# Three fp32r passes for the expert down product of a perceiver layer, with the down weights split on GpSimd

## The chip, the cores and the metric

One Trainium2 chip, one of its cores. The metric is the device time of one execution in microseconds (us), as the median of several runs. PE is TensorE, DVE is VectorE, ACT is ScalarE, POOL is GpSimd, SP is SyncE; a core has one of each, and they meet at semaphores.

## The reference

```
x = x + xattn(layernorm(x), ctx)        # 128 latent tokens, 2048 keys, 16 heads of 128
x = x + gated_block(layernorm(x))       # 256 -> 2*512 -> 256
# the part that the change touches: E = 16 experts, H = 256, I = 224, top 4
logits = einsum('bsh,eh->bse', x, router_w) + expert_bias
scores = softmax(logits); top_w, top_idx = top_k(scores, 4); top_w /= sum(top_w)
g = einsum('bsh,khe->bske', x, gate_proj)
u = einsum('bsh,khe->bske', x, up_proj)
act = silu(g) * u
out = einsum('bske,keh->bskh', act, down_proj)
x = x + sum(out[top_idx] * top_w)
```

Here x is the layernorm of the stream; all data are fp32. The kernel computes all 16 experts for all 128 tokens and scales each expert's activations with the token's routing weight, which is zero where the expert isn't among the four.

## The kernel before

It is written engine by engine: each of `block.sync`, `block.gpsimd`, `block.tensor`, `block.scalar` and `block.vector` issues its instructions in the order of the source, and every dependence is a semaphore written by hand. An instruction that waits holds all that stands behind it on its engine. The stages are attention (keys, scores, exponentials, up to about 188 us), the gated block (to about 203 us), routing and the experts (to the end).

fp32 products of the attention and the gate/up stage are made of three fp32r passes: an operand is copied to a `_hi` tile of type fp32r, the rest (operand minus `_hi`) goes to a `_lo` tile, and PE adds hi*hi, hi*lo and lo*hi in PSUM (`halves_product`). The down product is not: it is one fp32 matmul for each chunk, which the compiler makes two instructions (L821).

The experts' work for expert e:

- ACT copies the gate and up weights, 128x896, to `gu_hi` (L937, `gate_up_high`), up to WS = 5 experts ahead. DVE makes `gu_lo` from them (L1236, `gate_up_low`); both of its inputs lie in SBUF.
- PE, `gate_up(e)` (L792 to L794): six passes, 448 columns each, into one of four banks.
- ACT: silu of the gate half to `silu_g` (L1027). DVE: `acts` = silu_g * routing weight * up half, read from PSUM (L1364).
- PE, `turn_acts(e)` (L813): the activations of all experts stand side by side in `acts`, 16*224 = 28 chunks of 128; `chunks(e)` names those that end with expert e: one where e is 0, 4, 8 or 12, else two. Each is transposed into `a_bank`. ACT copies them out to `actT` (L1021).
- PE, `down(e)` (L821): each chunk's `actT` times its 128x256 rows of `dww`, all 28 adding up in `d_bank`.

PE's loop runs gate_up(e), turn_acts(e-2), down(e-3). DVE's runs acts(e), then `gu_lo` of expert e+3 where e is at least 2 (expert 4's behind acts(0)). ACT's runs actT(e-2), silu(e), gu_hi(e+5). When the last down product is done, DVE forms `x3` (L1376), and SP stores it.

GpSimd adds up softmax terms in the attention (L476, `p_sum`, each addition waiting for the one before), then does three inverse roots for layernorms (L345) and last scales `x2` (L504), which waits for the gated block. The down weights are loaded in two transfers issued at about 170 us.

Of the kernel before, what the change touches and what calls it, by code (L numbers as in the profile page):

```python
# [22 lines left out]
F32 = mybir.dt.float32  # L23
F32R = mybir.dt.float32r
I32 = mybir.dt.int32
ALU = mybir.AluOpType
# [3 lines left out]
P = 128  # L30
# [3 lines left out]
def perceiver_layer(nc, x, ctx, Wq, Wk, Wv, Wo, gq, gk, gamma, beta, W_in, W_out, dt, router_w,  # L34
                    expert_bias, gate_proj, up_proj, down_proj, out):
    T, DM = x.shape[1], x.shape[2]
# [8 lines left out]
    E, I = gate_proj.shape[0], gate_proj.shape[2]  # L45
# [6 lines left out]
    TL = 2  # L52
    AR = 8
    QUAD = 4
    EC = E * I // P
# [22 lines left out]
    def at(name, shape, kb, dtype=F32):  # L78
        return nc.alloc_sbuf_tensor_at(name, shape, dtype, offset=base + int(kb * KB))
# [45 lines left out]
    dww = at("dww", [P, EC, DM], 64)  # L125
# [16 lines left out]
    acts = at("acts", [T, AR * I], 117)  # L142
    xmT_hi = at("xmT_hi", [P, DA, T], 43, F32R)
    xmT_lo = at("xmT_lo", [P, DA, T], 44, F32R)
    actT = at("actT", [P, 2, 2, T], 45)
    GU_AT = (16, 23, 164, 171, 178)
    gu_hi = [at(f"gu_hi{i}", [P, DA, 2 * I], kb, F32R) for i, kb in enumerate(GU_AT)]
    gu_lo = [at(f"gu_lo{i}", [P, DA, 2 * I], kb + 3.5, F32R) for i, kb in enumerate(GU_AT)]
# [84 lines left out]
    gu_bank, a_bank, d_bank, l_bank = bank[1:1 + GU], bank[5:7], bank[7], bank[0]  # L233
# [29 lines left out]
    def chunks(e):  # L263

        q = e // QUAD * QUAD
        return range(q * I // P + (e - q) * I // P, q * I // P + (e - q + 1) * I // P)

    FIRST_OF = {lo: n for n, (lo, hi) in enumerate(EXPERTS)}

    def sem(name):  # L270
# [8 lines left out]
    ld_dw = sem("ld_dw")  # L279
# [13 lines left out]
    xT_out_a, xT_out_v, s1_ready, xh_ready, xl_ready, gh_ready, gl_ready, actT_ready = map(sem, (  # L293
        "xT_out_a", "xT_out_v", "s1_ready", "xh_ready", "xl_ready", "gh_ready", "gl_ready", "actT_ready"))
    xT_turned, pr_done, clip_done, sig_done, oo_ready, mo_done, x2_ready = map(sem, (
        "xT_turned", "pr_done", "clip_done", "sig_done", "oo_ready", "mo_done", "x2_ready"))
    dt_neg, dt_exp, lg_done, lg_max, lg_exp = map(sem, ("dt_neg", "dt_exp", "lg_done", "lg_max", "lg_exp"))
    gu_done, silu_done, act_ready, at_done, dn_done, x3_ready, stored = map(sem, (
        "gu_done", "silu_done", "act_ready", "at_done", "dn_done", "x3_ready", "stored"))
    dve_seq, gg_ready, rq_ready, guess_ready = map(sem, ("dve_seq", "gg_ready", "rq_ready", "guess_ready"))  # L300
# [17 lines left out]
    with block:  # L318
# [128 lines left out]
        @block.gpsimd  # L447
        def _(pool):
            pool.memset(ident[:, :], 0.0).then_inc(ident_made, 1)
            pool.wait_ge(ident_made, 1)  # L450
            pool.affine_select(out=ident[:, :], in_=ident[:, :], compare_op=ALU.not_equal, fill=1.0, base=0,
                               pattern=[[-1, P]], channel_multiplier=1).then_inc(ident_made, 1)
            pool.memset(mhalf[:, :], -0.5).then_inc(mhalf_made, 1)
            pool.memset(ones[:, :], 1.0).then_inc(ones_made, 1)
            inv_root(pool, 0, 0)
            newton(pool, rq[:, :], qsq[:, :], ta[:, 0:H], 0, rq_ready)

            def norms(g):
                mean_squares(pool, g)
                pool.wait_ge(kv_ready, g + 1)  # L460
                key_norms(pool, g)
                pool.wait_ge(rk_ready, g + 1)

            def sums(g, t0, t1):

                acc, p = p_sum[g % 2], sT[g % 2]
                for t in range(t0, t1):
                    pool.wait_ge(p_ready, KT * g + t + 1)
                    if t == 0:
                        if g >= 2:  # L470
                            pool.wait_ge(sum_done, g - 1)
                        continue
                    if t > 1:
                        pool.wait_ge(p_seq, sum_steps[0])
                    sum_steps[0] += 1
                    ins = nc.gpsimd.tensor_tensor(out=acc[:, :], in0=p[:, 0, :] if t == 1 else acc[:, :], in1=p[:, t, :],  # L476
                                                  op=ALU.add)
                    ins.then_inc(p_seq, 1)
                if t1 == (KT if g < G - 1 else P_SUM):
                    pool.wait_ge(p_seq, sum_steps[0])  # L480
                    pool.memset(mark[:, :], 0.0).then_inc(p_summed, 1)

            sum_steps = [0]
            for g in range(3):
                norms(g)
                if g == 1:
                    pool.wait_ge(ld_gb, 64)
                    pool.tensor_scalar(out=gamma_c[:, :], in0=gamma_c[:, :], scalar1=(1.0 + EPS) ** -0.5, scalar2=0.0,
                                       op0=ALU.mult, op1=ALU.add).then_inc(gamma_ready, 1)
            sums(0, 0, KT)  # L490
            sums(1, 0, 6)
            norms(3)
            pool.wait_ge(k_done, G * KT)
            pool.memset(before[:, :, :], 1.0).then_inc(before_made, 1)
            pool.wait_ge(before_made, 1)
            pool.affine_select(out=before[:, :, :], in_=before[:, :, :], compare_op=ALU.is_gt, fill=0.0, base=0,
                               pattern=[[1, E], [-1, E]], channel_multiplier=0).then_inc(before_made, 1)
            sums(1, 6, KT)
            sums(2, 0, KT)
            sums(3, 0, P_SUM)  # L500
            inv_root(pool, 1, 1)
            inv_root(pool, 2, 0)
            inv_root(pool, 3, 0)
            pool.tensor_scalar(out=x2[:, :], in0=x2s[:, :], scalar1=float(DM), scalar2=0.0, op0=ALU.mult,  # L504
                               op1=ALU.add).then_inc(x2_ready, 1)


        @block.tensor
        def _(pe):
# [297 lines left out]
            def turn_acts(e):  # L807
                pe.wait_ge(act_ready, e + 1)
                if e >= 2:
                    pe.wait_ge(actT_ready, e - 1)  # L810
                for n, c in enumerate(chunks(e)):
                    c0 = P * c % (AR * I)
                    last = nc.tensor.transpose(a_bank[e % 2][:, T * n:T * n + T], acts[:, c0:c0 + P], ident[:, :])  # L813
                last.then_inc(at_done, 1)

            def down(e):
                pe.wait_ge(actT_ready, e + 1)
                if e == 0:
                    pe.wait_ge(ld_dw, 32)
                for n, c in enumerate(chunks(e)):  # L820
                    last = nc.tensor.matmul(d_bank[:, 0:DM], actT[:, e % 2, n, :], dww[:, c, :],  # L821
                                            start=(c == 0), stop=(c == EC - 1))
                last.then_inc(dn_done, 1)

            for e in range(E + TL + 1):
# [9 lines left out]
        def _(act):  # L835
# [22 lines left out]
            def flat(ap):  # L858
                return ap.rearrange("p a b -> p (a b)")
# [154 lines left out]
            for e in range(E + TL):  # L1014
                if e >= TL:
                    i = e - TL
                    act.wait_ge(at_done, i + 1)
                    if i >= 2:
                        act.wait_ge(dn_done, i - 1)
                    n = len(chunks(i))  # L1020
                    nc.scalar.activation(flat(actT[:, i % 2, 0:n, :]), a_bank[i % 2][:, 0:n * T],  # L1021
                                         ACT.Copy).then_inc(actT_ready, 1)
                if e < E:
                    act.wait_ge(gu_done, e + 1)
                    if e >= 2:
                        act.wait_ge(act_ready, e - 1)
                    nc.scalar.activation(silu_g[:, e % 2, :], gu_bank[e % GU][:, 0:I], ACT.Silu,  # L1027
                                         scale=rstd[:, 0:1]).then_inc(silu_done, 1)
                if e + WS < E:
                    gate_up_high(e + WS)  # L1030
# [3 lines left out]
        def _(dve):  # L1034
# [29 lines left out]
            def flat(ap):  # L1064
                return ap.rearrange("p a b -> p (a b)")
# [291 lines left out]
            link(nc.vector.scalar_tensor_tensor(out=top[:, :], in0=rank[:, :], scalar=float(TOP_K), in1=ex[:, :],  # L1357
                                                op0=ALU.is_lt, op1=ALU.mult))
            link(nc.vector.tensor_scalar(out=top_r[:, :], in0=top[:, :], scalar1=rstd[:, 0:1], scalar2=None, op0=ALU.mult))
            for e in range(E):  # L1360
                dve.wait_ge(silu_done, e + 1)
                if e > AR - 2:
                    dve.wait_ge(at_done, e - AR + 2)
                nc.vector.scalar_tensor_tensor(out=acts[:, e % AR * I:(e % AR + 1) * I], in0=silu_g[:, e % 2, :],  # L1364
                                               scalar=top_r[:, e:e + 1], in1=gu_bank[e % GU][:, I:2 * I],
                                               op0=ALU.mult, op1=ALU.mult).then_inc(act_ready, 1)
                if e == 0:
                    gate_up_low(EW + 2)
                if e == LL:
                    link(nc.vector.tensor_reduce(out=lstat[:, 2:3], in_=top[:, :], axis=AX.X, op=ALU.add))  # L1370
                    link(nc.vector.reciprocal(out=lstat[:, 3:4], in_=lstat[:, 2:3]))
                if LL <= e and e - LL + WS < E:
                    gate_up_low(e - LL + WS)
# [28 lines left out]
```

## Time and profile before

| | us |
|---|---|
| median of 3 runs | 243.7 (243.39 to 245.24) |
| the profiled execution, its own time | 244.19 |
| its span (first to last instruction) | 242.5 |
| PE busy | 231.6 |
| DVE busy | 180.9 |
| ACT busy | 175.8 |
| GpSimd busy | 99.8 |

A span is the stretch from the first to the last recorded instruction; the execution's own time lies 1.7 us above it. Busy time is the union of an engine's instructions; PE's matmuls overlap in the records, so the step from one start to the next says what one costs. Idle time is put down to the instruction that ended it. Many rows below give a start, a duration, an engine and a source line, then the output tile, the inputs and their shapes (partitions x columns).

### The profile page before, as it was taken

How to read it: one execution, taken by the hardware profiler on the slowest of the kernel's cores; microseconds unless marked ns; L12 is line 12 of the kernel's file. 1: busy time of each engine (PE TensorE's matmuls, PEld its weight loads, DVE VectorE, ACT ScalarE, POOL GpSimd, SP SyncE). 2: the span in 40 equal slices, each digit the busy share in tenths (PEclk: the TensorE clock that was granted, in tenths of full speed). 3: DMA queues.
4: the chain of work that ended last, by engine and by line, in shares of the span. 5: the costliest groups of instructions: out<-in, count | busy, mean ns of one | idle time of the engine just before them, and what ended most of it. 6: DMA issues, size and time to landing. Idle time of an engine off the chain costs nothing. (4 is left out here: it accounts for less than half of the span.)

```text
span 242.5 us, 3729 instructions
## 1 busy us (share of the span) xinstructions
PE 231.6 (96%) x1010; PEld 165.6 (68%) x1010; DVE 180.9 (75%) x331; ACT 175.8 (73%) x670; POOL 99.8 (41%) x150
## 2 busy tenths in 40 slices
PE   6989999999998999999999999999999888999995
PEld 5756768788886567656656757654366776888884
DVE  0855786699978798586887598798699578886631
ACT  3748998778896998869885766784674566977522
POOL 1000275045000489874648988668993102000000
PEclk9999999999999999999999999999999999999999
DMA  6999800000000000000490000035790930000000
GB/s 186 377 377 352 253 0 0 1 3 1 0 1 3 1 0 1 0 3 0 123 332 0 1 3 0 0 116 188 268 341 9 338 110 3 0 0 0 0 3 22
DMA packets 18724, 20.71 MB, mean 85 GB/s; under 512 B 2048, under 2 KB 17168, under 8 KB 18320
## 3 DMA queue, kind: packets, MB, share of 16 engines
q1 hardware_dynamic: 18560, 20.22, 25.0%
q10 hardware_dynamic: 144, 0.26, 0.3%
q8 instruction: 8, 0.13, 0.2%
q14 instruction: 12, 0.10, 0.1%
HBM read 20.35 MB, written 0.13 MB: 84 GB/s over the span
## 5 line engine op out<-in xcount | busy, mean ns | idle before, releaser
L476 POOL TENSOR_TENSOR p_sum<-p_sum,sT 128x512 f32<-128x512 f32 x50 | 66.4, 1328 | 15.1 <-ACT sT L919 8.9
L658 PE MATMUL bank<-sT,ctx_sb 128*128 128x512 f32 x128 | 57.9, 595 | 0.2 <-ACT sT L919 0.2
L959 ACT ACTIVATE bank<-bank 128x128 f32<-128x128 f32 x192 | 51.4, 270 | 6.8 <-PE bank L547 6.6
L1175 DVE TENSOR_TENSOR bank<-sT,bank 128x512 f32<-128x512 f32 x52 | 36.2, 695 | 9.2 <-ACT sT L905 7.6
L919 ACT ACTIVATE sT<-sT 128x1024 f32<-128x1024 f32 x31 | 33.1, 1072 | 11.2 <-DVE sT L1198 11.1
L658 PEld LDWEIGHTS bank<-sT,ctx_sb 128*128 128x128 f32 x128 | 23.5, 189 | 25.5 <-issue 21.0
L905 ACT ACTIVATE sT<-bank,rk 128x128 f32<-128x128 f32 x120 | 33.5, 383 | 7.4 <-PE bank L547 7.2
L1198 DVE TENSOR_TENSOR sT<-sT,bank 128x1024 f32<-128x1024 f32 x31 | 37.2, 1214 | 0.3 <-issue 0.3
L959 ACT ACTIVATION_READ_ACCUMULATOR bank<-bank 128x1 f32 x192 | 37.1, 193 | 0.0
L545 PE MATMUL bank<-u_hi,ctxT_hi 128*128 128x512 f32 x64 | 27.2, 425 | 1.6 <-DVE sT L1157 1.6
L545 PE MATMUL bank<-wk_hi,ctxT_hi 128*128 128x512 f32 x60 | 28.2, 470 | 0.0
L1157 DVE TENSOR_TENSOR sT<-bank,rk 128x512 f32<-128x512 f32 x34 | 23.2, 685 | 2.9 <-PE bank L547 2.9
L547 PE MATMUL bank<-u_hi,ctxT_lo 128*128 128x512 f32 x64 | 25.0, 391 | 0.0
L546 PE MATMUL bank<-u_lo,ctxT_hi 128*128 128x512 f32 x64 | 25.0, 391 | 0.0
L547 PE MATMUL bank<-wk_hi,ctxT_lo 128*128 128x512 f32 x60 | 23.6, 394 | 0.0
L546 PE MATMUL bank<-wk_lo,ctxT_hi 128*128 128x512 f32 x60 | 23.4, 391 | 0.0
L1236 DVE TENSOR_TENSOR gu_lo<-guw,gu_hi 128x896 fp32r<-128x896 f32 x16 | 17.4, 1085 | 2.2 <-ACT gu_hi L937 2.1
L1142 DVE BATCH_NORM_STATS2 bn<-bank 128x6 f32<-128x128 f32 x64 | 14.1, 284 | 4.0 <-PE bank L547 3.9
L545 PEld LDWEIGHTS bank<-u_hi,ctxT_hi 128*128 128x128 f32 x64 | 12.0, 188 | 6.2 <-DVE sT L1157 2.9
L937 ACT ACTIVATE gu_hi<-guw 128x896 fp32r<-128x896 f32 x16 | 15.2, 956 | 0.0
L1364 DVE SCALAR_TENSOR_TENSOR acts<-silu_g,top_r,bank 128x224 f32<-128x224 f32 x16 | 7.2, 448 | 10.4 <-ACT silu_g L1027 10.3
L821 PE MATMUL bank<-dww,actT 128*128 128x256 f32 x56 | 14.7, 383 | 0.0
(177 smaller groups left out, 378.8 us busy)
## 6 DMA issues: line engine op xcount, KB each, us to landing
dww<-in_L_ffn_down_proj SPq DMA_DIRECT2D x2, 1792.0 KB, 9.9
guw<-in_L_ffn_gate_proj SPq DMA_DIRECT2D x4, 672.0 KB, 6.0
guw<-in_L_ffn_up_proj SPq DMA_DIRECT2D x4, 672.0 KB, 7.3
wq_sb<-in_L_xattn_Wq SPq DMA_DIRECT2D x1, 2048.0 KB, 11.1
wo<-in_L_xattn_Wo SPq DMA_DIRECT2D x1, 2048.0 KB, 13.0
ctx_sb<-in_ctx SPq DMA_DIRECT2D x4, 256.0 KB, 4.9
wv<-in_L_xattn_Wv SPq DMA_DIRECT2D x1, 1024.0 KB, 8.5
w_in_sb<-in_L_attn_W_in SPq DMA_DIRECT2D x1, 1024.0 KB, 16.1
```

What stands on the lines that cost most here:

```text
L476: ins = nc.gpsimd.tensor_tensor(out=acc[:, :], in0=p[:, 0, :] if t == 1 else acc[:, :], in1=p[:, t, :], op=ALU.add)
L545: nc.tensor.matmul(dst, w_hi, m_hi, start=True, stop=False)
L546: nc.tensor.matmul(dst, w_hi, m_lo, start=False, stop=False)
L547: return nc.tensor.matmul(dst, w_lo, m_hi, start=False, stop=True)
L658: nc.tensor.matmul(c_home(g)[:, :], ctx_sb[:, kt, :], sT[g % 2][:, kt, :], start=(kt == 0), stop=(kt == KT - 1)).then_inc(c_done, 1)
L905: last = nc.scalar.activation(sT[g % 2][:, kt, T * j:T * j + T], s_bank[n % 3][:, T * j:T * j + T], ACT.Copy, scale=rk[:, g, j, kt:kt + 1])
L919: nc.scalar.activation(two, two, ACT.Exp).then_inc(p_ready, 2)
L959: last = nc.scalar.activation(kj, kj, ACT.Square, accum_out=ssq[:, g, j, t:t + 1])
L1157: nc.vector.tensor_tensor(out=sT[g % 2][:, kt, :].rearrange("p (h t) -> p h t", t=T), in0=s_bank[n % 3][:, :].rearrange("p (h t) -> p h t" ...
L1175: ins = nc.vector.tensor_tensor(out=m_all[:, :] if kt == KT - 1 else m_bank[:, :], in0=sT[g % 2][:, kt, :], in1=sT[g % 2][:, 0, :] if kt = ...
L1198: nc.vector.tensor_tensor(out=two, in0=two, in1=shift_home(g)[:, :].unsqueeze(1).to_broadcast([P, 2, GH * T]), op=ALU.subtract).then_inc(s ...
L1236: nc.vector.tensor_tensor(out=flat(gu_lo[e % WS][:, :, :]), in0=gu_loaded(e), in1=flat(gu_hi[e % WS][:, :, :]).bitcast(F32), op=ALU.subtra ...
```

## The change

The weights of the down product are split into `dw_hi` and `dw_lo` by GpSimd, in 14 pairs of chunks, behind everything else in its queue. `dw_hi` has four pair slots, so that pair n from the fourth on waits for the product that read pair n-4; `dw_lo` takes the place of the weights in SBUF. ACT's copy of the transposed activations now writes an fp32r tile, `actT_hi`; DVE subtracts it from PSUM to `actT_lo` (`acts_low`), at the head of its round. PE makes three passes of each chunk. What waited for `actT_ready` on PE waits for `atl_ready`, and down(e) for `dw_ready`, the count of pairs.

```diff
-    actT = at("actT", [P, 2, 2, T], 45)
+    actT_hi = at("actT_hi", [P, 2, 2, T], 45, F32R)
+    actT_lo = at("actT_lo", [P, 2, 2, T], 188, F32R)
+    DR = 4
+    dw_hi = at("dw_hi", [P, DR, 2, DM], 152, F32R)
+    dw_lo = at("dw_lo", [P, EC, DM], 64, F32R)
...
+    def expert_of(c):
+
+        return next(e for e in range(E) if c in chunks(e))
...
             pool.tensor_scalar(out=x2[:, :], in0=x2s[:, :], scalar1=float(DM), scalar2=0.0, op0=ALU.mult,
                                op1=ALU.add).then_inc(x2_ready, 1)
+            pool.wait_ge(ld_dw, 32)
+            for n in range(EC // 2):
+                if n >= DR:
+                    pool.wait_ge(dn_done, expert_of(2 * (n - DR) + 1) + 1)
+                pair = dww[:, 2 * n:2 * n + 2, :].rearrange("p a b -> p (a b)")
+                hi = dw_hi[:, n % DR, :, :].rearrange("p a b -> p (a b)")
+                pool.tensor_scalar(out=hi, in0=pair, scalar1=1.0, scalar2=0.0, op0=ALU.mult,
+                                   op1=ALU.add).then_inc(dw_hi_done, 1)
+                pool.wait_ge(dw_hi_done, n + 1)
+                pool.tensor_tensor(out=dw_lo[:, 2 * n:2 * n + 2, :].rearrange("p a b -> p (a b)"), in0=pair, in1=hi.bitcast(F32),
+                                   op=ALU.subtract).then_inc(dw_ready, 1)
...
             def turn_acts(e):
                 pe.wait_ge(act_ready, e + 1)
                 if e >= 2:
-                    pe.wait_ge(actT_ready, e - 1)
+                    pe.wait_ge(atl_ready, e - 1)
...
             def down(e):
-                pe.wait_ge(actT_ready, e + 1)
-                if e == 0:
-                    pe.wait_ge(ld_dw, 32)
+                pe.wait_ge(atl_ready, e + 1)
+                pe.wait_ge(dw_ready, chunks(e)[-1] // 2 + 1)
                 for n, c in enumerate(chunks(e)):
-                    last = nc.tensor.matmul(d_bank[:, 0:DM], actT[:, e % 2, n, :], dww[:, c, :],
-                                            start=(c == 0), stop=(c == EC - 1))
+                    last = halves_product(d_bank[:, 0:DM], (actT_hi[:, e % 2, n, :], actT_lo[:, e % 2, n, :]),
+                                          (dw_hi[:, c // 2 % DR, c % 2, :], dw_lo[:, c, :]), c == 0, c == EC - 1)
                 last.then_inc(dn_done, 1)
...
-                    nc.scalar.activation(flat(actT[:, i % 2, 0:n, :]), a_bank[i % 2][:, 0:n * T],
+                    nc.scalar.activation(flat(actT_hi[:, i % 2, 0:n, :]), a_bank[i % 2][:, 0:n * T],
                                          ACT.Copy).then_inc(actT_ready, 1)
...
-            for e in range(E):
+            def acts_low(i):
+                n = len(chunks(i))
+                dve.wait_ge(actT_ready, i + 1)
+                if i >= 2:
+                    dve.wait_ge(dn_done, i - 1)
+                nc.vector.tensor_tensor(out=flat(actT_lo[:, i % 2, 0:n, :]), in0=a_bank[i % 2][:, 0:n * T],
+                                        in1=flat(actT_hi[:, i % 2, 0:n, :]).bitcast(F32),
+                                        op=ALU.subtract).then_inc(atl_ready, 1)
+
+            for e in range(E + TL):
+                if e >= TL:
+                    acts_low(e - TL)
+                if e >= E:
+                    continue
```

GpSimd, the end of its program before (semaphores in brackets; `rstd` are the inverse roots, `x_89` is `x2`):

```order
L481 MEMSET mark 128x1 [waits p_seq]
L345 TENSOR_TENSOR rstd<-var,mhalf 128x1 [waits var_ready] x3
L504 TENSOR_SCALAR x_89<-x2s 128x256
L318 UNCONDITIONAL_BRANCH
```

And the same place of the change, up to its second and its last pair:

```order
L354 TENSOR_TENSOR rstd<-var,mhalf 128x1 [waits var_ready] x3
L513 TENSOR_SCALAR x_89<-x2s 128x256
L521 TENSOR_SCALAR dw_hi<-dww 128x512 [waits ld_dw]
L524 TENSOR_TENSOR dw_lo<-dww,dw_hi 128x512 [waits dw_hi_done]
L521 TENSOR_SCALAR dw_hi<-dww 128x512
L524 TENSOR_TENSOR dw_lo<-dww,dw_hi 128x512 [waits dw_hi_done]
...
L521 TENSOR_SCALAR dw_hi<-dww 128x512 [waits dn_done]
L524 TENSOR_TENSOR dw_lo<-dww,dw_hi 128x512 [waits dw_hi_done]
L327 UNCONDITIONAL_BRANCH
```

28 new rows stand behind the `x2` row, where the queue ended.

DVE, two rounds in the middle of the experts, before:

```order
L1364 SCALAR_TENSOR_TENSOR acts<-silu_g,top_r,bank 128x224 [waits silu_done]
L1236 TENSOR_TENSOR gu_lo_113<-guw_83,gu_hi_108 128x896 [waits gu_done,gh_ready]
L1364 SCALAR_TENSOR_TENSOR acts<-silu_g,top_r,bank 128x224 [waits silu_done]
L1236 TENSOR_TENSOR gu_lo_114<-guw_83,gu_hi_109 128x896 [waits gu_done,gh_ready]
L1364 SCALAR_TENSOR_TENSOR acts<-silu_g,top_r,bank 128x224 [waits silu_done]
```

The same rounds of the change (numbers behind tile names differ by the tiles that were added):

```order
L1384 TENSOR_TENSOR actT_lo<-bank,actT_hi 128x256 [waits dn_done,actT_ready]
L1396 SCALAR_TENSOR_TENSOR acts<-silu_g,top_r,bank 128x224 [waits silu_done]
L1255 TENSOR_TENSOR gu_lo_116<-guw_83,gu_hi_111 128x896 [waits gu_done,gh_ready]
L1384 TENSOR_TENSOR actT_lo<-bank,actT_hi 128x256 [waits dn_done,actT_ready]
L1396 SCALAR_TENSOR_TENSOR acts<-silu_g,top_r,bank 128x224 [waits silu_done]
L1255 TENSOR_TENSOR gu_lo_117<-guw_83,gu_hi_112 128x896 [waits gu_done,gh_ready]
```

One row is added to each round, ahead of `acts`, and with it a wait for ACT and, from the third on, for a down product.

PE, a down product and the start of the next gate/up product, before:

```order
L821 MATMUL bank<-dww,actT 128x256 [waits actT_ready]
L821 MATMUL bank<-dww,actT 128x256
L792 MATMUL bank<-gu_hi_109,xmT_hi 128x448 [waits act_ready,gl_ready]
```

And of the change:

```order
L812 MATMUL bank<-dw_hi,actT_hi 128x256 [waits dw_ready,atl_ready]
L813 MATMUL bank<-dw_lo,actT_hi 128x256
L814 MATMUL bank<-dw_hi,actT_lo 128x256
L812 MATMUL bank<-dw_hi,actT_hi 128x256
L813 MATMUL bank<-dw_lo,actT_hi 128x256
L814 MATMUL bank<-dw_hi,actT_lo 128x256
L812 MATMUL bank<-gu_hi_112,xmT_hi 128x448 [waits act_ready,gl_ready]
```

Six passes stand for two fp32 matmuls (four instructions on the chip), and the first of them waits for GpSimd's count; the gate/up product of the next expert stands behind it.

## Rows read from the trace of the kernel before

**Rows 1.** The page: its span, and busy time of PE.

```profile
span 242.5 us, 3729 instructions
PE 231.6 (96%) x1010; PEld 165.6 (68%) x1010; DVE 180.9 (75%) x331; ACT 175.8 (73%) x670; POOL 99.8 (41%) x150
```

**Rows 2.** Stretch of the experts: length, busy us and (instructions) by engine, clock, DMA.

```profile
207.80:239.80 32.00, 31.98 (x165) 27.72 (x163) 19.25 (x30) 19.55 (x42) 0.00 (x0) 1.00 0.00 1
```

**Rows 3.** Chain that ended last: start us, length us, engine, line.

```profile
220.74 0.86 PE bank L821 x4
...
230.29 0.20 PE bank L792
...
231.51 0.22 PE bank L813 x2
231.72 0.86 PE bank L821 x4
...
238.05 1.74 PE bank L821 x8
...
239.82 0.48 DVE x L1376
```

**Rows 4.** Timeline of PE, one-column products: start us, length us.

```profile
186.36 1.02 PE L676 MATMUL bank<-ones,p_odd 128*128 128x1 f32 x8
```

**Rows 5.** Groups by line, 196 to 242.5: count, busy us, mean ns, idle before.

```profile
L1027 ACT ACTIVATE silu_g<-bank,rstd 128x224 f32<-128x224 f32 x16 | 7.2, 448 | 0.0
...
L1334 DVE TENSOR_TENSOR xmT_lo<-bank,xmT_hi 128x256 fp32r<-128x256 f32 x1 | 0.4, 424 | 0.1
```

**Rows 6.** Timeline of DVE, routing and experts.

```profile
203.98 1.08 DVE L1236 TENSOR_TENSOR gu_lo<-guw,gu_hi 128x896 fp32r<-128x896 f32 x1
...
205.52 0.42 DVE L1350 TENSOR_TENSOR cmp_a<-lg 128x256 f32<-128x256 f32 x1
...
206.43 0.43 DVE L1353 SCALAR_TENSOR_TENSOR cmp_b<-cmp_a,cmp_b 128x256 f32<-128x256 f32 x1
...
212.02 0.44 DVE L1364 SCALAR_TENSOR_TENSOR acts<-silu_g,top_r,bank 128x224 f32<-128x224 f32 x1
212.38 1.08 DVE L1236 TENSOR_TENSOR gu_lo<-guw,gu_hi 128x896 fp32r<-128x896 f32 x1
...
213.38 0.44 DVE L1364 SCALAR_TENSOR_TENSOR acts<-silu_g,top_r,bank 128x224 f32<-128x224 f32 x1
...
230.58 1.08 DVE L1236 TENSOR_TENSOR gu_lo<-guw,gu_hi 128x896 fp32r<-128x896 f32 x1
```

**Rows 7.** Timeline of ACT, the last copy of transposed activations.

```profile
238.09 0.38 ACT L1021 ACTIVATE actT<-bank 128x256 f32<-128x256 f32 x1 [0.79 <-PE bank L813]
```

**Rows 8.** Timeline of GpSimd, its last instruction.

```profile
204.16 1.17 POOL L504 TENSOR_SCALAR x<-x2s 128x256 f32<-128x256 f32 x1
```

**Rows 9.** Timeline of GpSimd, single softmax additions.

```profile
171.16 1.28 POOL L476 TENSOR_TENSOR p_sum<-p_sum,sT 128x512 f32<-128x512 f32 x1
172.59 1.27 POOL L476 TENSOR_TENSOR p_sum<-p_sum,sT 128x512 f32<-128x512 f32 x1
174.00 2.14 POOL L476 TENSOR_TENSOR p_sum<-p_sum,sT 128x512 f32<-128x512 f32 x1
...
179.13 1.54 POOL L476 TENSOR_TENSOR p_sum<-p_sum,sT 128x512 f32<-128x512 f32 x1
```

**Rows 10.** Groups of GpSimd over the span, its tensor_scalar rows.

```profile
L431 POOL TENSOR_SCALAR ta<-ta 128x64 f32<-128x64 f32 x12 | 2.9, 243 | 1.1
...
L431 POOL TENSOR_SCALAR ta<-ta 128x16 f32<-128x16 f32 x3 | 0.6, 203 | 0.3
```

**Rows 11.** Timeline of DVE beside those softmax additions.

```profile
173.92 1.09 DVE L1236 TENSOR_TENSOR gu_lo<-guw,gu_hi 128x896 fp32r<-128x896 f32 x1 [2.13 <-ACT gu_hi L937]
...
180.59 0.68 DVE L1211 TENSOR_TENSOR p_odd<-sT,p_odd 128x512 f32<-128x512 f32 x1
181.37 1.57 DVE L1211 TENSOR_TENSOR p_odd<-sT,p_odd 128x512 f32<-128x512 f32 x1
```

More of the change, by code:

```diff
@@ L297, in perceiver_layer @@
     dt_neg, dt_exp, lg_done, lg_max, lg_exp = map(sem, ("dt_neg", "dt_exp", "lg_done", "lg_max", "lg_exp"))
+    dw_hi_done, dw_ready, atl_ready = map(sem, ("dw_hi_done", "dw_ready", "atl_ready"))
     gu_done, silu_done, act_ready, at_done, dn_done, x3_ready, stored = map(sem, (
```

## The prediction, on record before the changed kernel ran

> **What bounds the kernel now.** I read the page's busy shares first, then the chain of work that ended last, then a table of stretches, then single instructions of GpSimd (POOL) and VectorE (DVE). TensorE (PE) is busy 96% of the span [rows 1], and through the experts, 207.8 to 239.8 us, 31.98 of 32.00 us, at full granted clock, while GpSimd does nothing [rows 2]. The chain shows one expert's round on PE: six gate/up passes from 230.29 to 231.51, 0.20 us each, two transposes in 0.22, the down product of two chunks in 0.86 [rows 3]. So a chunk of the down product costs 0.43 us (two instructions), 28 chunks 12.0 us, and every hundredth saved there would be saved in the end, if nothing else came to bind. After PE's last product DVE's final row starts at 239.82 us; it takes 0.48 [rows 3], and the rest up to 242.5 is the store.
>
> **What the change removes and adds on PE.** Removed: 2 fp32 instructions for each of 28 chunks. Added: 3 fp32r passes of 256 columns. No row has that shape. From above it is bounded by the 448-column fp32r pass, 0.20 us; from below by a transposed 128-column block, 0.11 us [rows 3], and by the one-column products, 8 in 1.02 us, thus at most 0.13 with a weight load each [rows 4]. In proportion to columns 0.20 gives 0.12, which I take: 0.36 a chunk in place of 0.43, so 28 x 0.07 = 2.0 us less on PE (2.8 less to 5.0 more at the ends). That is all that the change can give, 0.8%.
>
> **What it adds on DVE.** 16 low halves of the activations: 12 of 256 columns and 4 of 128. The same operation at 256 columns took 0.42 us [rows 5], so about 6.2 us in all. A DVE round was 0.36 (start of an `acts` row to the next) plus 1.00 (start of `gu_lo` to the next), 1.36 back to back [rows 6]; it becomes 1.8 against PE's 2.1. It fits, as long as `gu_lo` doesn't wait. In each round the low half waits for ScalarE's high half, and `acts` stands behind it; but ScalarE's silu, which `acts` needs anyway, comes after that high half too (0.45 beside 0.42 [rows 5]), so this costs nothing. Only in the tail is the cover short: transposes end, ScalarE 0.38 [rows 7], DVE 0.42 and hand-overs against the 0.7 that remain of the product before, about 0.3 us more.
>
> **What it adds on GpSimd, where I see the cost.** 14 pairs of chunks, each a copy to fp32r (tensor_scalar) and a subtraction (tensor_tensor), both 128x512, after everything else in the queue. The last of that, the `x2` row, ended at 204.16 + 1.17 = 205.33 us [rows 8]. The 36 us of idle time ahead of the end look ample.
> - Subtraction: 1.28 us where undisturbed, 1.43 from start to start when each waits for the one before on its own engine [rows 9]. The new one waits so for its copy, so 0.15 for that wait.
> - Copy: 0.203 us at 16 columns and 0.243 at 64 [rows 10], a slope of 0.83 ns a column, which gives 0.62 us at 512. The only large one, 256 columns, took 1.17 us and would give 2.33. But it ran beside DVE's `gu_lo` of 203.98 to 205.06 [rows 6, 8] and ended 0.27 us after it, near what 256 columns need by the slope (0.21): it looks held, not slow. I take 0.62; the bounds are 0.62 and 2.33, with a subtraction's 1.28 between. fp32r output has no row on GpSimd.
> - A pair: 0.62 + 0.15 + 1.28 = 2.05 us, 14 pairs 28.7. Alone, GpSimd would be done at 234.0 us, before it is needed.
>
> Then the holds. The additions of the softmax sums are 1.28 us each except where DVE runs an instruction with both inputs in SBUF: 2.14 beside `gu_lo` (173.92, 1.09 us), and 1.54 at 179.13, with the 0.68 row of `p_odd` at its end [rows 9, 11]. It goes both ways: a `p_odd` addition asked for at 181.37, in the middle of one of GpSimd's, took 1.57 instead of 0.68 [rows 11]. DVE rows with one input in PSUM run on beside it. The Trainium skill states this as a rule (GPSIMD Engine Reference, section 1, Specifications): the SBUF interfaces are shared with VectorE, in contention with DVE instructions that have two SBUF inputs; the trace agrees, by 2.14 against 1.28. [...]
>
> Inside the experts DVE has still 12 `gu_lo` rows to run (experts 4 to 15), all while GpSimd has its pairs to do. Each costs GpSimd 2.14 - 1.28 = 0.86 us, or, by the smaller case, 1.54 - 1.28 = 0.26 for a 0.68 row, and 0.26 + (1.09 - 0.68) = 0.67 for this one. I take 0.8: 12 x 0.8 = 9.6. Three routing rows with two SBUF inputs at 205.52 to 206.86 [rows 6] cost about 0.2 each, 0.6. `acts` and the new low half read one input from PSUM and cost nothing.
>
> **The sum.** GpSimd ends its last pair at 205.33 + 28.7 + 9.6 + 0.6 = 244.2 us. The last expert's two chunks (26, 27) are that pair (its product began at 238.05 + 0.87 = 238.92 before): six passes, 0.72, and the hand-overs, so DVE's last row starts at about 245.0 in place of 239.82. That is 5.2 us later; everything behind is unchanged. PE's 2.0 us vanish in its waits, since it stands at `dw_ready` with all the gate/up work queued behind it; ScalarE and DVE wait with it. The low halves are early and cost nothing then. The loss starts late: pair k is ready near 206 + 3.1k, and down product 5 (5 pairs, 221.5) was begun at 220.74 before [rows 3], so the first third runs nearly as now. Routing is delayed by up to 2 us, too, as its three rows alternate with GpSimd's first ones; that shifts PE but not GpSimd, so it is covered by what follows. The four slots of `dw_hi` don't bind, for pair n needs a product that lies about two experts back.
> The profiled execution took 244.19 us, so 249.4; it lay 0.5 above the median 243.7, so the forecast is 248.9 us, 2.1% slower. Its own range, holds of 0.65 to 1.0 and a copy up to 0.75, is 247 to 253.
>
> **The rivals.**
> 1. *PE still bounds* (not slower). The holds cost GpSimd little, since a `gu_lo` often falls into its 0.15 us gaps. For it speaks that a 0.68 row cost only 0.26; against it that the 1.09 row cost 0.86. PE would begin its last product at 238.92 - 2.0 + 0.3 = 237.2, and up to 1 later for the routing; so it decides where the pairs end by about 237.5, thus with holds below (237.5 - 234.6) / 12 = 0.24. Then the time is 243.7 - 2.0 + 0.3, up to 1 more for the routing: 242 to 243. With holds of 0.3 to 0.45 the loss is partly hidden, 243 to 245. 0.17 together.
> 2. *The copy is slow.* At a subtraction's price, 1.28, 14 x 0.66 = 9.2 us more: 258. At 2.33 it would be 273. For it: the 1.17 row. Against it: the slope, and the hold that explains the row. 0.13.
> 3. *DVE becomes the bound*: each `gu_lo` waits for a whole subtraction. A round is then 0.42 + 0.36 + 1.00 + 1.28 = 3.1 us for 11 rounds, from 210.3 to 244 at the last `gu_lo`; before, that row began at 230.58 [rows 6] and PE's end lay 9.2 us behind it, much of that PE's queue; I estimate that 4 would be left once DVE is the one waited for: PE's end 248, 8 us later than now, so 252. For it: the 1.57 row. Against: a wait is 0.4 to 0.6 on average, for a row can come anywhere in GpSimd's 2.05. 0.1.
> 4. *fp32r passes of 256 columns cost 0.20*: 5.0 us more on PE, 2.5 a round, still under GpSimd's. The time stays near 249.5; it is inside my forecast.
> Forecast 0.60.
>
> **How the numbers follow.** About 1% is what a measurement here can tell from no change. Slower by over 1% (above 246.1): forecast, rivals 2 and 3, 0.83, less 0.02 for the forecast's own low edge. Within 1% (241.3 to 246.1): most of rival 1 and that edge, 0.15. Faster: 0.04, where fp32r passes take 0.11 and nothing holds. The range 244 to 257 leaves out the clean half of rival 1 and the slow end of rival 2, some 0.2.
>
> **What would show it.** GpSimd busy without a gap from 205.3 to about 244; subtractions of 1.28 beside some of 2.1; copies of 0.62, some 1.5. PE waiting ahead of the down products for GpSimd from about expert 6, none of note for `acts`. Down passes at 0.12 us. `gu_lo` rows of 1.09 to 2.3. Wrong, if copies without DVE beside them are over 0.8, if PE never waits, or if DVE has no idle time in the rounds.

## The result and the profile after

The changed kernel takes 248.95 us, median of 4 executions (248.78 to 249.63); the kernel before, beside it, 243.58 (4 executions). The ratio is 1.0215, 95% interval 1.0192 to 1.0239. The profiled execution took 248.87 us, span 247.1.

The page of the changed kernel: span, busy times, clock, and three groups of its fifth part (beside [rows 1]):

```profile
span 247.1 us, 3858 instructions
PE 233.2 (94%) x1038; PEld 167.2 (68%) x1038; DVE 194.9 (79%) x347; ACT 176.1 (71%) x670; POOL 134.8 (55%) x178
...
PEclk9999999999999999999999999999999999799999
...
L1255 DVE TENSOR_TENSOR gu_lo<-guw,gu_hi 128x896 fp32r<-128x896 f32 x16 | 24.9, 1559 | 2.2 <-ACT gu_hi L956 2.1
...
L524 POOL TENSOR_TENSOR dw_lo<-dww,dw_hi 128x512 fp32r<-128x512 f32 x14 | 19.8, 1416 | 1.2
...
L521 POOL TENSOR_SCALAR dw_hi<-dww 128x512 fp32r<-128x512 f32 x14 | 15.5, 1110 | 2.5 <-PE bank L814 2.4
```

GpSimd has 35 us of new work, and `gu_lo`, 1.08 us where undisturbed, has a mean of 1.56; one slice of the clock row is at 7. The table of stretches (length; busy time of PE, PEld, DVE, ACT, POOL; clock), which answers to [rows 2]:

```profile
207.50:210.00 2.50, 0.20 (x2) 0.00 (x0) 2.36 (x6) 1.63 (x3) 2.33 (x4) 1.00 0.00 0
210.00:213.00 3.00, 2.92 (x10) 2.56 (x10) 2.96 (x7) 1.45 (x3) 2.92 (x3) 0.50 0.00 0
...
220.00:228.00 8.00, 7.74 (x49) 7.02 (x49) 8.00 (x10) 5.64 (x11) 7.83 (x6) 1.00 0.00 0
228.00:236.00 8.00, 7.43 (x47) 6.43 (x46) 8.00 (x13) 3.22 (x9) 7.75 (x6) 1.00 0.01 2
```

Before, PE had no idle time through the experts. Now it does nothing for 2.4 us from 207.7 on and then runs at a granted clock of 0.50 (1.2 GHz) for 3 us; and from 220 to 236 us it is DVE that has no idle time at all, with GpSimd at 97%. The chain of the changed kernel (start, length), where [rows 3] had nothing but PE up to DVE's last row:

```profile
234.74 0.41 DVE actT_lo L1384
235.15 0.35 DVE acts L1396
235.50 0.62 DVE gu_lo L1255
236.12 0.32 issue
...
236.46 1.08 issue
237.54 0.42 DVE actT_lo L1384
238.00 0.39 PE bank L812
```

PE's product waits for `actT_lo`, which stands in DVE's queue behind `gu_lo`; the "issue" steps lie inside that `gu_lo` row. DVE's timeline, routing and the last `gu_lo` (beside [rows 6]):

```profile
204.93 0.67 DVE L1369 TENSOR_TENSOR cmp_a<-lg 128x256 f32<-128x256 f32 x1
205.63 1.41 DVE L1370 SCALAR_TENSOR_TENSOR cmp_b<-cmp_a,before 128x256 f32<-128x256 f32 x1
207.07 0.72 DVE L1372 SCALAR_TENSOR_TENSOR cmp_b<-cmp_a,cmp_b 128x256 f32<-128x256 f32 x1
...
208.28 0.67 DVE L1376 SCALAR_TENSOR_TENSOR top<-rank,ex 128x16 f32<-128x16 f32 x1
208.99 0.55 DVE L1378 TENSOR_SCALAR top_r<-top,rstd 128x16 f32<-128x16 f32 x1
209.57 0.45 DVE L1396 SCALAR_TENSOR_TENSOR acts<-silu_g,top_r,bank 128x224 f32<-128x224 f32 x1
...
235.42 2.19 DVE L1255 TENSOR_TENSOR gu_lo<-guw,gu_hi 128x896 fp32r<-128x896 f32 x1
...
244.51 0.48 DVE L1408 SCALAR_TENSOR_TENSOR x<-bank,lstat,x 128x256 f32<-128x256 f32 x1 [1.07 <-PE bank L814]
```

GpSimd's timeline, first pair, a copy that took longer, a slot's wait and the last subtraction, which ended at 243.36:

```profile
204.71 0.61 POOL L521 TENSOR_SCALAR dw_hi<-dww 128x512 fp32r<-128x512 f32 x1
205.41 1.35 POOL L524 TENSOR_TENSOR dw_lo<-dww,dw_hi 128x512 fp32r<-128x512 f32 x1
...
210.82 1.47 POOL L521 TENSOR_SCALAR dw_hi<-dww 128x512 fp32r<-128x512 f32 x1
...
216.05 0.71 POOL L521 TENSOR_SCALAR dw_hi<-dww 128x512 fp32r<-128x512 f32 x1 [2.40 <-PE bank L814]
...
242.08 1.28 POOL L524 TENSOR_TENSOR dw_lo<-dww,dw_hi 128x512 fp32r<-128x512 f32 x1
```

And the waits from 200 us on (total, times, longest). None of PE's is for GpSimd; a wait for two semaphores is put down to the one that came last:

```profile
PEld bank L812 <- DVE actT_lo L1384: 3.7, 7, 0.7
...
PEld bank L833 <- DVE acts L1396: 2.7, 1, 2.7
POOL dw_hi L521 <- PE bank L814: 2.4, 1, 2.4
...
PE bank L812 <- DVE actT_lo L1384: 1.8, 6, 0.4
```

To set runs side by side I use one stretch of the profiled executions, "the stage": from the start of GpSimd's last `rstd` row to the start of DVE's last `x` row. Before 36.18 us, after 41.45.

### The profile page after: what moved, and what is told of

Read it like the earlier page. It is cut to its first block and busy times, and to the rows that moved or that the text cites. A ratio compares the mean times of both kernels' runs of the same rounds, so it can differ in the third digit from the quotient of the medians.

```text
span 247.1 us, 3858 instructions
## 1 busy us (share of the span) xinstructions
PE 233.2 (94%) x1038; PEld 167.2 (68%) x1038; DVE 194.9 (79%) x347; ACT 176.1 (71%) x670; POOL 134.8 (55%) x178
## 5 line engine op out<-in xcount | busy, mean ns | idle before, releaser
L1255 DVE TENSOR_TENSOR gu_lo<-guw,gu_hi 128x896 fp32r<-128x896 f32 x16 | 24.9, 1559 | 2.2 <-ACT gu_hi L956 2.1
L524 POOL TENSOR_TENSOR dw_lo<-dww,dw_hi 128x512 fp32r<-128x512 f32 x14 | 19.8, 1416 | 1.2
L1040 ACT ACTIVATE actT_hi<-bank 128x256 fp32r<-128x256 f32 (+1 forms) x16 | 5.7, 358 | 15.9 <-PE bank L833 15.9
L521 POOL TENSOR_SCALAR dw_hi<-dww 128x512 fp32r<-128x512 f32 x14 | 15.5, 1110 | 2.5 <-PE bank L814 2.4
L354 POOL TENSOR_TENSOR rstd<-var,mhalf 128x1 f32<-128x1 f32 x4 | 2.2, 553 | 26.9 <-DVE var L1076 26.9
```

What stands on the lines that cost most here:

```text
L1255: nc.vector.tensor_tensor(out=flat(gu_lo[e % WS][:, :, :]), in0=gu_loaded(e), in1=flat(gu_hi[e % WS][:, :, :]).bitcast(F32), op=ALU.subtra ...
```

## The experiments

Two explanations were open: the length of GpSimd's queue sets the end, as the prediction has it, or DVE's rows, held by GpSimd, do. Each expectation below names a theory and a rival of its own. Diffs are against the changed kernel unless said.

**No split in the experts, first try.**

One pair is split ahead of the second layernorm's root and read by every down product; the loop over the pairs is gone.

```diff
+            pair = dww[:, 0:2, :].rearrange("p a b -> p (a b)")
...
-            for n in range(EC // 2):
-                if n >= DR:
...
-                pe.wait_ge(dw_ready, chunks(e)[-1] // 2 + 1)
+                pe.wait_ge(dw_ready, 1)
```

> The change with only one pair of chunks split by GpSimd, at about 185 us and so ahead of the experts; all 28 down products read that pair, so the sums are of wrong weights but every instruction of PE, ACT and DVE is that of the change. Theory (the shared SBUF access of GpSimd's split and of DVE rows with two SBUF inputs costs the time): gu_lo back at 1.09 us each, routing as short as before, no slow clock, PE without waits in the rounds; 243.6 - 2.0 + 0.3 = 241.9 us. Rival (DVE is over-full by its own 16 added rows, 6.2 us): DVE busy all through the rounds still, PE waits for actT_lo, 246 or more.

246.06 us (244.57 to 247.46), ratio 1.0107 (1.0052 to 1.0162). The time alone would fit the rival, but `gu_lo` was back at 1.08 us and DVE stood idle for ACT for 5.6 us of the experts, so DVE was not over-full. The early pair itself had held a `p_odd` addition of the attention (1.57 us against 0.69), and three of four executions ran at a mean clock of 0.992, so the run did not measure what it was made for. The next one has no pair at all.

**No split at all.** All down products read one stand-in tile, `dw_x`, that GpSimd rounds from x at the very start of the kernel; the down weights are left out.

```diff
+            pool.tensor_scalar(out=dw_x[:, :], in0=x_sb[:, :], scalar1=1.0, scalar2=0.0, op0=ALU.mult,
+                               op1=ALU.add).then_inc(dw_ready, 1)
...
-            for n in range(EC // 2):
-                if n >= DR:
...
-                                          (dw_hi[:, c // 2 % DR, c % 2, :], dw_lo[:, c, :]), c == 0, c == EC - 1)
+                                          (dw_x[:, :], dw_x[:, :]), c == 0, c == EC - 1)
```

> The change without GpSimd's split; the down products read one stand-in tile that GpSimd rounds from x at the start of the kernel (so the sums are of wrong weights). This does what the first such run meant to do, without two GpSimd rows beside the last softmax additions. Its expert stage (first inverse root of the last layernorm to DVE's last row) was 35.9 us against 36.2 before. Theory: nothing else differs, 243.56 - 0.3 = 243.2. Rival (the added DVE rows cost more in other executions, where the clock falls): 244.5 to 246.

243.60 us (11 executions), ratio 1.0005 (0.999 to 1.002). So all of the 5.4 us hangs on GpSimd's split; and, which I had not expected to this extent, the three passes gain nothing even with the split for free.

**The same without `actT_lo`**

```diff
-                pe.wait_ge(atl_ready, e + 1)
+                pe.wait_ge(actT_ready, e + 1)
...
-                    last = halves_product(d_bank[:, 0:DM], (actT_hi[:, e % 2, n, :], actT_lo[:, e % 2, n, :]),
+                    last = halves_product(d_bank[:, 0:DM], (actT_hi[:, e % 2, n, :], actT_hi[:, e % 2, n, :]),
```

> The same without DVE's actT_lo rows (the high half is read twice): only PE's three passes in place of two fp32 instructions are left of the change. At 0.12 us a pass, 28 x (0.43 - 0.36) = 2.0 us less than before: 241.5. If the passes gain nothing on the path: 243.5.

241.73 us, ratio 0.9921 (0.9907 to 0.9934). The passes alone give 1.95 us (243.68 beside it), where 2.0 was worked out; `actT_lo` takes 1.87 of it back. DVE's last row, with `actT_lo` (first fence) and without (second):

```profile
237.57 0.42 DVE L1377 TENSOR_TENSOR actT_lo<-bank,actT_hi 128x256 fp32r<-128x256 f32 x1 [1.00 <-ACT actT_hi L1033]
239.07 0.48 DVE L1401 SCALAR_TENSOR_TENSOR x<-bank,lstat,x 128x256 f32<-128x256 f32 x1 [1.07 <-PE bank L805]
```

```profile
237.08 0.48 DVE L1388 SCALAR_TENSOR_TENSOR x<-bank,lstat,x 128x256 f32<-128x256 f32 x1 [1.98 <-PE bank L805]
```

From the end of PE's last gate/up pass (234.78 and 233.64) to PE's end (239.04 and 237.05) it is 4.26 us against 3.41: 0.85 in the tail, where each transposed block now passes two engines. Another 0.8 lies in the first rounds after routing: three of PE's rounds take from 208.04 to 215.09 us with `actT_lo` and from 207.67 to 213.95 without (from gate/up pass to gate/up pass), and the nine behind them 18.31 in both runs. The last 0.2 is not in this stage of the two profiled executions, and no row places it. PE's wait for it in the run with `actT_lo` (total, times, longest):

```profile
PEld bank L803 <- DVE actT_lo L1377: 1.8, 4, 0.6
```

**`gu_lo` with one input in PSUM** (experts 4 to 15 subtract a PSUM bank in place of `gu_hi`; this changes their values and takes away one SBUF input).

```diff
+                    hi = l_bank[:, 0:2 * I].unsqueeze(1).to_broadcast([P, DA, 2 * I])
```

> The change, but the gu_lo subtractions of experts 4 to 15 take their second input from a PSUM bank (whose contents are not the high halves, so low halves are wrong); same count and size of instructions on every engine. Theory of the shared access: gu_lo 1.1 us each, copies on GpSimd 0.62, nothing held in the rounds; what remains is the longer routing (2.3 us) and the slow clock after it (about 1.5), so 243.6 - 2.0 + 0.3 + 3.8 = 245.7 us. Rival (GpSimd's own 28.7 us and DVE's own rows set the pace, without any holds): no change, 249.

246.56 us, ratio 1.0107 (1.0041 to 1.0173): two executions at 245.1 and 245.4 with a mean clock of 1.0, two at 247.7 with 0.993. `gu_lo` fell to 1.08 us each, and the median lies 2.4 us below that of the changed kernel. The two executions with the lower clock were 2.5 us longer than the other two.

**The split started behind routing.** One wait, `act_ready`, ahead of the first pair.

```diff
+            pool.wait_ge(act_ready, 1)
             for n in range(EC // 2):
```

> The change, with GpSimd's first copy waiting for the first expert's activations, so that routing runs with nothing beside it. Theory (the routing delay of 2.3 us and the slow clock after it are hidden, since GpSimd's 28.7 us and the holds by gu_lo set the end): GpSimd starts at 207.7 in place of 204.7, but has no routing holds and no wait for a slot, so it ends within 0.5 us of before, 248.5 to 249.5; granted clock 1.0 throughout. Rival (routing delay and slow clock are on the path): 248.95 - 2.3 - 1.5 = about 245.2.

250.82 us, ratio 1.0301 (1.0285 to 1.0317). The expectation, 248.5 to 249.5, was missed. Routing took as long as before and the clock stayed up, yet the time rose. Here GpSimd's queue is the bound: its pairs run from 208.85 to 246.10 (it was to start at 207.7), and PE's largest wait is for it:

```profile
PE bank L813 <- POOL dw_lo L525: 6.3, 9, 1.2
```

**Both of these**, the late start and the PSUM input, in one kernel.

> The change with both causes of holds taken away: GpSimd starts behind routing, and gu_lo of experts 4 to 15 reads its second input from PSUM (wrong low halves). GpSimd still does its 28 instructions, 28.7 us from 207.7 on, to 236.4 or a little later. Theory (only the shared SBUF access costs time): as without the split at all, 243.2. Rival (GpSimd's count of pairs paces PE even without holds): 245 or more.

243.65 us (10 executions), ratio 1.0003 (0.9988 to 1.0019). With 14 pairs split, but no hold between them and routing or `gu_lo`, the kernel is as fast as with no split. Its groups give the prices alone:

```profile
L525 POOL TENSOR_TENSOR dw_lo<-dww,dw_hi 128x512 fp32r<-128x512 f32 x14 | 18.1, 1293 | 1.2
L1259 DVE TENSOR_TENSOR gu_lo<-guw,bank 128x896 fp32r<-128x896 f32 x12 | 13.0, 1082 | 0.0
...
L522 POOL TENSOR_SCALAR dw_hi<-dww 128x512 fp32r<-128x512 f32 x14 | 8.7, 621 | 3.2 <-DVE acts L1403 3.1
```

The pairs run from 209.26 to 236.88 us, 1.97 each. In the run before, with real `gu_lo`, they took 37.25 - 27.6 = 9.65 us more, 0.80 for each of the 12 `gu_lo` rows.

**DVE relieved instead:** the changed kernel without `actT_lo`, by the edit shown above for the kernel with no split.

> The change without DVE's actT_lo rows: the pass of the low half reads the high half once more, so its share is wrong; PE's count is the same. Theory of a lockstep (gu_lo, copy and subtraction one after the other through the shared access, 2.8 us a pair, with actT_lo and acts beside the two of GpSimd): gu_lo only waits longer, 0 to 1 us less, about 248.3. Rival (DVE is the bound by the sum of its rows): 12 to 14 rounds shorter by 0.33 to 0.4 us each, about 244.5.

249.02 us, ratio 1.0216 (1.0169 to 1.0262): no change in the median, though the stage of the profiled execution is 0.7 us shorter, 40.76. GpSimd still ends at 243.08, and PE now waits for it:

```profile
PE bank L812 <- POOL dw_lo L524: 2.0, 2, 1.1
```

**The copies alone.** No subtraction; PE reads `dw_hi` twice.

```diff
-                pool.wait_ge(dw_hi_done, n + 1)
-                pool.tensor_tensor(out=dw_lo[:, 2 * n:2 * n + 2, :].rearrange("p a b -> p (a b)"), in0=pair, in1=hi.bitcast(F32),
-                                   op=ALU.subtract).then_inc(dw_ready, 1)
```

> The change with GpSimd's 14 copies and no subtractions (the product with the low half of the weights reads the high half, so it is wrong); same rows on PE, DVE and ACT. GpSimd's own work falls to 14 x 0.7 = 9.8 us, so its queue can't set the end. Only the holds of routing stay: if each of its rows waits up to 0.55 us for a copy, routing is 1 to 1.5 us longer: 244.6 to 245.1, and about 2 more where the clock falls. Rival (even single-input copies with all the waits hold DVE in the rounds): 247 or more.

243.60 us (10 executions), ratio 1.0005 (0.9988 to 1.0019): nothing lost against the kernel with no split, where 1 us or more was expected. From `lg` to `acts` it took 3.67 us (2.84 before), since the first four copies ran beside routing, but `gu_lo` had a mean of 1.16, within what DVE has room for.

**The kernel before, with a split that nobody reads**, started at once, and in a second run behind `acts(0)`. The diff is against the kernel before; the last line is the second run's and stands ahead of the loop.

```diff
+            for n in range(EC // 2):
+                if n > 0:
+                    pool.wait_ge(dw_lo_done, n)
...
+            pool.wait_ge(act_ready, 1)
```

> The kernel before, with GpSimd's 14 copies and 14 subtractions of the down weights added at the same place of its queue, into tiles that nobody reads and nobody waits for; PE keeps its fp32 down products. Theory of the shared access: routing is longer by 2.3 us, gu_lo rows take up to 2.2 us, DVE's round of 1.4 grows to 2.2 or 2.4 beside PE's 2.1; 246 to 248 us. Rival (the change loses because PE waits for GpSimd's count of pairs): 243.6, no change.

> The kernel before with GpSimd's split that nobody waits for, now started behind the first expert's activations. It was 247.8 with the start beside routing. Theory (there, most of the 4.2 us came from routing, 2.3 us longer, and the slow clock that followed; DVE's rounds of 1.4 us with a hold of about 0.8 stay near PE's 2.1): 244 to 244.8 and clock 1.0. Rival (the held gu_lo rows in the rounds cost PE the time): 246 or more.

At once: 247.81 us, ratio 1.0165 (1.0111 to 1.0218), stage 40.57: routing held as in the changed kernel (5.28 us from `lg` to `acts`), PE idle for 2.4 us up to 210.39, the granted clock at 0.50 from about 211.8 to 215.2. That is 4.4 us in the stage without one instruction that needs the split. Late: 247.70, ratio 1.0178, where 244 to 244.8 was expected. The reason is one that I overlooked: an execution ends with the last instruction of any engine, and DVE's `x` row is as early as before (stage 36.18), while GpSimd works on alone:

```profile
244.35 1.26 POOL L519 TENSOR_TENSOR dw_lo<-dww,dw_hi 128x512 fp32r<-128x512 f32 x1
...
239.31 0.48 DVE L1392 SCALAR_TENSOR_TENSOR x<-bank,lstat,x 128x256 f32<-128x256 f32 x1 [2.35 <-PE bank L837]
```

So held `gu_lo` rows cost the old rounds nothing (there DVE has room), and the whole 4.4 us of the first of the two came from routing (2.4 of it) and from what followed, of which the clock is what the rows show.

**Eight slots of `dw_hi`** in place of four.

```diff
-    DR = 4
+    DR = 8
```

> The change with eight slots for the high halves in place of four, so that GpSimd never waits for a down product to free one (in the change it waited 2.4 us ahead of its fifth copy). Nothing else differs. If GpSimd's queue sets the end: up to 2.4 us less, 246.6 to 247.5. If DVE's rounds with their held gu_lo set it as much (DVE's last actT_lo ended 0.1 us after GpSimd's last subtraction): no change, 249. Since leaving out actT_lo gave nothing, I take 247.5.

250.08 us, ratio 1.0264 (1.0244 to 1.0283): slower still, where 247.5 was expected. GpSimd's wait for a slot was gone, it was done at 242.93, and DVE's line became longer: its `gu_lo` rows of the experts went from 1.72 to 1.81 (its group in both kernels, the changed one first), the stage from 41.45 to 42.62. Two of the four executions had a mean clock of 1.0 and took 249.80 and 250.31 us, the other two 0.993 and 249.85 and 250.38: no cost of the clock's slow stretch shows here.

```profile
L1255 DVE TENSOR_TENSOR gu_lo<-guw,gu_hi 128x896 fp32r<-128x896 f32 x12 | 20.6, 1717 | 0.0
```

```profile
L1255 DVE TENSOR_TENSOR gu_lo<-guw,gu_hi 128x896 fp32r<-128x896 f32 x12 | 21.8, 1814 | 0.0
```

**Four pairs moved to GpSimd's idle time in the gated block**, the other ten behind routing (eight slots; `split_pair(n)` is the body of the loop over the pairs).

```diff
             inv_root(pool, 2, 0)
+            for n in range(4):
+                split_pair(n)
             inv_root(pool, 3, 0)
...
+            pool.wait_ge(act_ready, 1)
+            for n in range(4, EC // 2):
+                split_pair(n)
```

> The whole change, with pairs 0 to 3 split in GpSimd's idle stretch of the gated block (from about 193.2 us, behind the second layernorm's inverse root and ahead of the third's at 203.06) into slots that are free then (eight slots, as in e9), and the other ten started behind acts(0), so that routing stays short. Four pairs of 1.97 are 7.9 us, to about 201.5, ahead of the root with 1.5 us to spare, more or less by what the gated block's DVE rows hold. In the experts GpSimd has 10 x 1.97 = 19.7 us of rows and about 10 holds of 0.8 left, from 208.3 to about 236, so it no longer ends last. Theory (held gu_lo rows make DVE's line the longer one, as in e9): gu_lo stays at 1.6 or more; the eleven rounds of DVE took 25.5 us in the changed kernel, now from about 208.3 in place of 209.9 and with no stretch at half clock: 246 to 247.5 us. Rival (only the length of GpSimd's queue costs anything): the time falls to that of the change with no split at all, 243.5 to 244.5. A third way: the early pairs hold DVE in the gated block and the x2 row comes later than before.

249.61 us, ratio 1.0211 (1.0169 to 1.0254): no better than the changed kernel, where 246 to 247.5 was expected. Two things worked together: the third way that the expectation names, early pairs that hold DVE in the gated block, and the held `gu_lo` of its theory. GpSimd's and DVE's timelines:

```profile
193.42 0.62 POOL L516 TENSOR_SCALAR dw_hi<-dww 128x512 fp32r<-128x512 f32 x1
194.12 1.27 POOL L519 TENSOR_TENSOR dw_lo<-dww,dw_hi 128x512 fp32r<-128x512 f32 x1
...
206.02 0.55 POOL L354 TENSOR_TENSOR rstd<-var,mhalf 128x1 f32<-128x1 f32 x1 [4.33 <-DVE var L1082]
...
239.31 1.29 POOL L519 TENSOR_TENSOR dw_lo<-dww,dw_hi 128x512 fp32r<-128x512 f32 x1
```

```profile
194.13 1.41 DVE L1086 TENSOR_SCALAR y<-x,mv,rstd 128x256 f32<-128x256 f32 x1
...
198.41 1.41 DVE L1338 TENSOR_TENSOR oo<-zz,sg 128x256 f32<-128x256 f32 x1
...
245.64 0.48 DVE L1414 SCALAR_TENSOR_TENSOR x<-bank,lstat,x 128x256 f32<-128x256 f32 x1 [1.07 <-PE bank L820]
```

The `rstd` row comes 3.0 us later than in the changed kernel (203.06), and 0.3 of that was there before the first early pair. `y` and the first `oo`, 0.41 and 0.43 us in the kernel before, took 1.41 each. And in the stage, 39.62 us, with short routing, GpSimd was done at 240.60, 5 us ahead of the `x` row. There DVE alone set the end: 3.4 us over the kernel before.

## Why the prediction came out

The time was right, 248.95 us against 248.9, and of its reasons about half; that the two numbers lie so close is luck, as the terms below show.

**What held.** The passes: 0.12 us each, 1.95 us together, all of it lost. The copy: 0.62 us alone, not slow. The hold: 0.80 us for each `gu_lo` where GpSimd's queue binds. The pair was 1.97 us and not 2.05, so 27.6 in place of 28.7. GpSimd's 14 pairs took 38.65 us from 204.71 on, against 38.9 worked out (28.7 + 9.6 + 0.6); but of these, 2.4 were the wait for a slot that was said not to bind. Without it and the 27.6 of the pairs, 8.65 are left for the holds, where 10.2 was added. So the pairs and the holds were 2.65 too high together, and a wait that was put at nothing made up for it.

**What did not: "PE waits at `dw_ready`".** In the changed kernel it never did: for every product the pair was ready ahead of `actT_lo`, for the last one by 0.08 us. And the prediction named "DVE has no idle time in the rounds" as a sign that it would be wrong: it has none. The failed step is the DVE round of 1.8 us, said to fit "as long as `gu_lo` doesn't wait". The text itself gave the wait, 0.4 to 0.6 on average, but only to argue against the third rival, and added it to no round. Measured it was 0.63 (`gu_lo` 1.72 against 1.09), so 1.8 + 0.63 = 2.4 us against PE's 2.1; the eleven rounds from 209.93 to 235.42 took 2.32 each. That is the third rival's mechanism at half its price.

**Two lines bind at once.** GpSimd's last pair ended at 243.36 us and the last `actT_lo` at 243.44, side by side:

```profile
243.02 0.42 DVE L1384 TENSOR_TENSOR actT_lo<-bank,actT_hi 128x256 fp32r<-128x256 f32 x1 [1.02 <-ACT actT_hi L1040]
```

Each engine's rows hold the other's. Relieve DVE (no `actT_lo`) and GpSimd still ends at 243.08: 249.02. Relieve GpSimd (eight slots) and DVE is held more: 250.08. Start GpSimd late and it ends last: 250.82. Let it end 5 us early (four early pairs) and DVE's line alone still costs 3.4 us in the stage. Only where the hold itself is gone (the PSUM input, with the late start) or the subtraction is (copies alone) does the time fall all the way, to 243.6. So the forecast of the sum was near because the line that it followed was one of two of equal length.

**"Up to 2 us of routing, covered by what follows."** Five rows were held, not three; from `lg` to `acts` it took 5.18 us against 2.84, and PE had nothing to do for 2.4. What the prediction did not have is what came behind that: the granted clock at 0.50 for 3 us. PE's timeline, the last pass ahead of the gap, the first instruction after it, and passes at 0.37 from start to start where 0.20 is usual:

```profile
207.34 0.36 PE L814 MATMUL bank<-gu_hi,xmT_lo 128*128 128x448 f32 x1
210.07 0.48 PE L833 MATMUL bank<-ident,acts 128*128 128x128 f32 x1 [2.37 <-DVE acts L1396]
...
211.10 0.57 PE L814 MATMUL bank<-gu_hi,xmT_lo 128*128 128x448 f32 x1
211.47 0.57 PE L812 MATMUL bank<-gu_hi,xmT_hi 128*128 128x448 f32 x1
```

The unread split shows the two together at 4.4 us where nothing else binds. How much of it is left in the changed kernel, beside the held rounds, no run took apart: the late start removes it and at once makes GpSimd the bound. For the clock alone there is a sign that little is left: with eight slots, where DVE's held rounds bind, executions with and without the slow stretch took as long. Late downs also kept the slots full, which is where the wait of 2.4 us comes from.

**"`actT_lo` costs nothing in the rounds and 0.3 in the tail."** It costs 1.87. In the tail the term was mis-sized, 0.85 for 0.3, as every transposed block waits for the second hop and not the last one alone. Another 0.8 is in the first rounds, where the cover was said to be complete; 0.2 stays unplaced. So even a free split would have ended level: 1.95 - 1.87.

**Clean rivals.** "PE still bounds" and "the copy is slow" are out. Left untried is a split of fewer pairs on GpSimd, or one on another engine; since the gain to be had is 0.1 us, neither could beat the kernel before by what can be measured, unless `actT_lo` went too.

## What to carry to other kernels

Price a row on an idle GpSimd with its holds in both directions: what it loses to each DVE row with two SBUF inputs, and what each such row loses to it; then add the second to DVE's round before calling that round covered. Look first at the place where GpSimd's new work starts: a few short DVE rows with PE waiting behind them (routing here) can cost as much as the long stretch that follows: 4.4 us in the unread split, where nothing else bound, against 3.4 for the held rounds behind a short routing. And price the helper row of a cheaper product (here the low half of its operand) before the split of the weights: it took 1.87 of the 1.95 us by itself.

## What the hardware showed that was not expected

- The hold goes by whole instructions: the `gu_lo` row of 235.42 ended at 237.61, 0.94 us behind the end of the subtraction of 235.38 to 236.67, and the copy begun at 236.64 ended at 238.10, 0.49 behind `gu_lo`. It hits short rows hardest: `top`, 16 columns, took 0.67 us against 0.17. The Trainium skill (GPSIMD Engine Reference, section 1, Specifications) names, besides two SBUF inputs, DVE instructions in a 2-port mode; `y` and `top_r`, tensor_scalar rows without a second SBUF tensor, took 1.41 for 0.41 and 0.55 for 0.23 beside GpSimd's rows, which agrees if they run in such a mode, and no row here shows the mode.
- GpSimd's copy, with one input, is held as well and holds in turn: up to 1.47 us for 0.62 beside `gu_lo` in the changed kernel, and routing 0.8 us longer with the copies alone.
- An idle stretch of 2.4 us on PE was followed by 3 us at half clock in the changed kernel. In the kernel with the unread split about 1.4 us of passes at full clock came between the two, and with eight slots two of four executions had no slow stretch (mean clock 1.0). The Trainium skill (TensorE: Matmul & The Clock Gate, Part 1) has a monitor that sets the clock by how busy PE was; the rows agree in that the fall comes behind the idle stretch.
- Taking away a wait (eight slots) made the kernel 1.1 us slower.
